# No matmuls of ones ahead of the first keys in a three-layer attention and expert kernel

## The edit

The 9 products of ones at the beginning are not issued. TensorE still waits for the tile of ones to be written, and then goes on to the first keys. The three later uses of the same helper stay.

```diff
-WARM_UP, KEEP_WARM = 9, 11
+KEEP_WARM = 11
...
             pe.wait_ge(S["ones_ok"], 1)
-            keep_warm(WARM_UP, 7)
             first_keys(0)
             first_keys(1)
```

## What the kernel has to compute

```python
def reference(x, ctx_768, ...):
    # x: (16, 64, 512), ctx_768: (16, 512, 384)
    x = x + cross_attention(layernorm(x), ctx_768, Wq, bq, Wk, bk, Wv, bv, Wo, bo)
    x = x + cos_attention_and_mlp(layernorm(x), W_Q, W_K, W_V, W_O, ln1, ln2, W1, b1, W2, b2)
    x = x + routed_experts(layernorm(x), router_w, router_b, weights1, bias1, weights2, bias2)
    return x

def cross_attention(x, y, ...):
    q = split_heads(x @ Wq + bq)                    # 16 heads of 32
    k = split_heads(y @ Wk + bk)                    # y @ Wk is what the first keys compute
    v = split_heads(y @ Wv + bv)
    weights = softmax(q @ k.T * scale)
    return join_heads(weights @ v) @ Wo + bo
```

## Baseline

| what | before |
|---|---|
| time, median of 3 runs (lowest to highest) | 189.71 us (188.93 to 195.31) |
| the profiled execution's own time | 188.19 us |
| span of its slowest core, core 3 | 186.2 us |
| spans of its 8 cores | 177.1 to 186.2 us |
| TensorE matmul busy | 169.9 us (91%), 1,256 instructions |
| VectorE, ScalarE, GpSimd busy | 112.7, 92.0, 114.8 us |
| products of ones, all four places | 11.2 us, 76 matmul instructions of 311 ns |
| chain that ended last, by engine | PE 45%, DVE 22%, POOL 13%, DMA 9%, ACT 5%, issue 4% |

### Its profile

The page is one execution under the profiler, slowest core; times in us unless marked ns, Lnnn a source line. Parts: engine busy times, 40 slices in busy tenths (PEclk is TensorE's granted clock), DMA queues, the critical chain, the costliest instruction groups (busy, mean ns, idle before and its releaser), DMA issues.

```text
span 186.1 us, 3160 instructions; the slowest of 8 cores (177.1 to 186.2 us)
## 1 busy us (share of the span) xinstructions
PE 169.9 (91%) x1256; PEld 138.3 (74%) x1256; DVE 112.7 (61%) x222; ACT 92.0 (49%) x146; POOL 114.8 (62%) x86
## 2 busy tenths in 40 slices
PE   7399999989998998897997999977899999999993
PEld 7278956867675888775987988965777788877772
DVE  0380774524557454899983324747929679779941
ACT  2420726243476348891277576975065677740000
POOL 0010892199225899004808999999597797999200
PEclk9999999999999999999999999999789999999999
DMA  4999999400515009319784399999998994000001
GB/s 128 256 310 294 299 325 348 178 0 4 185 48 190 35 7 324 127 21 370 289 308 166 104 340 342 310 340 326 340 391 299 373 282 169 0 0 4 0 0 56
DMA packets 7118, 36.68 MB, mean 197 GB/s; under 512 B 800, under 2 KB 1312, under 8 KB 3264
## 3 DMA queue, kind: packets, MB, share of 16 engines
q1 hardware_dynamic: 6672, 35.70, 56.0%
q10 hardware_dynamic: 432, 0.79, 1.4%
HBM read 36.22 MB, written 0.26 MB: 196 GB/s over the span
## 4 chain that ended last, share of the span: by engine, by line
PE 45%; DVE 22%; POOL 13%; DMA 9%; ACT 5%; issue 4%; DVEq 0%; POOLq 0%
PE psum L1065 13%; POOL split_arena L222 9%; DVE split_arena L472 8%; PE psum L794 6%; PE psum L796 5%; PE psum L795 5%; DMA plain_arena<-E 5%; DMA plain_arena<-ctxT 3%; DVE split_arena L760 2%; PE psum L861 2%; PE psum L873 2%; PE psum L822 2%; PE psum L827 2%; PE psum L828 2%; POOL split_arena L219 2%
## 5 line engine op out<-in xcount | busy, mean ns | idle before, releaser
L222 POOL TENSOR_TENSOR split_arena<-plain_arena,split_arena 128x512 fp32r<-128x512 f32 (+1 forms) x49 | 89.5, 1859 | 18.3 <-DVE plain_arena L637 11.5
L472 DVE TENSOR_TENSOR split_arena<-plain_arena,split_arena 128x512 fp32r<-128x512 f32 (+2 forms) x31 | 43.1, 1414 | 25.1 <-ACT split_arena L440 11.0
L794 PE MATMUL psum<-split_arena 128*128 128x512 f32 (+1 forms) x120 | 45.7, 381 | 2.7 <-DVE split_arena L472 1.2
L795 PE MATMUL psum<-split_arena 128*128 128x512 f32 (+1 forms) x120 | 43.4, 362 | 0.0
L796 PE MATMUL psum<-split_arena 128*128 128x512 f32 (+1 forms) x120 | 43.4, 362 | 0.0
L432 ACT CAST split_arena<-plain_arena 128x2048 fp32r<-128x2048 f32 x16 | 30.6, 1910 | 12.1 <-PE psum L1065 5.3
L794 PEld LDWEIGHTS psum<-split_arena 128*128 128x128 f32 x120 | 22.6, 188 | 11.5 <-issue 3.2
L796 PEld LDWEIGHTS psum<-split_arena 128*128 128x128 f32 x120 | 22.6, 189 | 3.7
L795 PEld LDWEIGHTS psum<-split_arena 128*128 128x128 f32 x120 | 22.7, 189 | 2.9
L1065 PE MATMUL psum<-split_arena 128*128 128x512 f32 x96 | 24.8, 414 | 0.0
L1065 PEld LDWEIGHTS psum<-split_arena 128*128 128x128 f32 x96 | 18.7, 198 | 4.7 <-issue 0.8
(11 more groups left out here) (118 smaller groups left out, 192.4 us busy)
## 6 DMA issues: line engine op xcount, KB each, us to landing
plain_arena<-E SPq DMA_DIRECT2D x16, 1024.0 KB, 9.1
plain_arena<-W SPq DMA_DIRECT2D x8, 1024.0 KB, 5.9
plain_arena<-WO SPq DMA_DIRECT2D x2, 1024.0 KB, 11.3
plain_arena<-WV SPq DMA_DIRECT2D x2, 1024.0 KB, 10.0
plain_arena<-ctxT SPq DMA_DIRECT2D x6, 256.0 KB, 9.9
plain_arena<-Wq SPq DMA_DIRECT2D x1, 1024.0 KB, 11.1
plain_arena<-Wo SPq DMA_DIRECT2D x1, 1024.0 KB, 15.2
plain_arena<-Wk ACTq DMA_DIRECT2D x3, 256.0 KB, 7.3
```

What stands on the lines that cost most here:

```text
L222: return g.tensor_tensor(dst, src, hi.bitcast(F32), ALU.subtract)
L472: return d.tensor_tensor(dst, src, hi.bitcast(F32), ALU.subtract)
L794: mm(dst, w[1], m[0], start=first, stop=False)
L795: mm(dst, w[0], m[1], start=False, stop=False)
```

## Forecast, written ahead of the run

The slowest core was to set the time, TensorE hardly waiting after the first keys: core 1 at 188.0 us, 1.8 us over core 3, taken as 1.2 us; 189.7 + 1.2 = 190.9 us, 8 in 10 between 189.2 and 192.9 us.

## On the chip

Slower: a run takes 0.63% more time than it did.

| what | before | after |
|---|---|---|
| first comparison, 22 executions each: median, lowest to highest | 188.81 us (185.24 to 195.31) | 188.44 us (186.65 to 189.38) |
| ratio of the first comparison | 1 | 1.0063, 95% interval 1.0032 to 1.0094 |
| second comparison, same chip, 22 and 12 executions: median | 188.80 us | 188.61 us |
| ratio of the second comparison | 1 | 1.0008, 95% interval 0.9971 to 1.0045 |
| span of the slowest core in the profiled execution | 186.2 us | 187.3 us |

No difference of 2% is to be seen; what there is lies between nothing and 0.6% by the two middle values, and up to 0.9% by the first interval.

A forecast was written before the change was run, and what follows sets the result against it.

The forecast's parts named there:

- the 1.2 us: Forecast net slowdown of the kernel, taken because later waits for weights may take up part of 1.8 us: 189.7 + 1.2 us.
- a computed 1.8 us: At the kernel's end, core 1 at 188.0 us was to stand this far over core 3 at 186.2 us.
- Taking the ones out brings nothing forward: At the beginning: ones run from 1.01 to 5.22 us while no data is there, so removing them gains nothing.
- Without the ones every core meets the keys at the lower clock: First keys: every core starts as core 3 did, 16 matmuls in 6.30 us, 0.39 us each, at 1.2 GHz.
- A core that was at full speed loses 2.67 us: First keys, 16 matmuls: 6.30 us in place of 3.63 us on a core at full speed from its first key.
- The core that ended last had nothing to lose: Core 3, slowest, got nothing from the ones in its first keys, so it was to stay at 186.2 us.
- Core 1, warm before and at 185.3 us, goes to 188.0 us at most and becomes the slowest, 1.2 us of which arrive: First-key loss of up to 2.67 us goes down the chain to core 1's end, 1.8 us over core 3; 1.2 us taken.
- TensorE might stay at the lower level through all 36 matmuls of the first keys: First keys: costs core 1 5.9 us, about 194.7 us of time; strongest way to over 2% slower, chance 0.11.

## Review

### Why the prediction was right, and where it was not

The prediction said 190.9 us on 189.7 us, a ratio of 1.006. The first comparison gave 1.0063 (1.0032 to 1.0094), the second, on one chip, 1.0008 (0.9971 to 1.0045). No difference of 2%, with a tendency to slower, was right; of the size of 1.2 us the first comparison says the same and the second almost nothing. The agreement with the first is partly luck: the 1.2 us were chosen below a computed 1.8 us, without a row for what is taken off, and that ratio rests on five executions of before. The 190.9 us themselves were not met: the median with the change was 188.44 us, because the start of 189.71 us was a median of three executions, and over 22 it was 188.81 us.

- **Taking the ones out brings nothing forward.** Right. The first keys wait for their data; they started at a mean of 6.7 us before and 6.5 us after.
- **Without the ones every core meets the keys at the lower clock.** Right. The first 12 matmuls took 4.18 to 5.26 us on all eight cores after the change, 2.86 to 5.28 us before. With 18 products of ones in place of 9, which ran until the keys came or at most 0.61 us short of them, they took 2.81 to 2.89 us on every core.
- **A core that was at full speed loses 2.67 us.** A little too much. From the first key to the query products the cores took 11.1 and 10.9 us in the mean in two profiles of the change and 8.7 us where all were at the full clock: 2.3 us. The prediction took one late core as the rule for all. It also read 0.39 us per matmul there as the pace of the lower clock, but that is the mean of 12 matmuls that took 5.28 us, 0.427 us apart but for the first group, and four that took 1.02 us. The clock rose between 8.7 and 13.2 us on the cores after the change.
- **The core that ended last had nothing to lose.** Right, and it is the main cause of the outcome. Cores 3 and 5, the slowest before at 186.2 and 186.1 us, had met their keys at the lower clock with the ones as well: the ones ended at 5.2 us, their data came 2.5 and 3.0 us later, and the 12 matmuls took 5.28 and 5.15 us. After the change the slowest was core 5 again, with 5.26 us. In a second profiled execution with the 9 ones at the beginning (it had ten more products later in the first keys) the two cores that met their keys at the full clock ended first and the six others after them. In 13 and 11 executions on one chip the first core to end lost 2.2 us and the last 0.4 us.
- **Core 1, warm before and at 185.3 us, goes to 188.0 us at most and becomes the slowest, 1.2 us of which arrive.** This is the step that failed. Core 1 did lose 2.1 us at the beginning (its query products started at 18.0 us, before 15.9 us), yet it ended at 185.4 us. The prediction carried the loss to the end as a fixed sum, with a deduction that it chose. A delay of all cores does go on to the end in part: 2.15 us of further products of ones put into the first keys made the kernel before 1.5 us slower (0.5 to 2.5 us). But for one core the way is no fixed sum: at the end of the MLP ScalarE does, in this order, a copy of expert weights, which waits for their transfer, and the MLP's last activations, on which the last down product waits, and this stage is long or short from core to core.

What was waited for in that stage, on core 1 before (us in total, times, longest):

```profile
PEld psum L794 <- DVE split_arena L472: 4.7, 1, 4.7
...
ACT split_arena L432 <- DMA plain_arena<-E: 2.5, 2, 2.2
```

and on core 2 before, which began the stage 0.6 us earlier:

```profile
PEld psum L794 <- DVE split_arena L472: 0.3, 1, 0.3
...
ACT split_arena L432 <- DMA plain_arena<-E: 0.3, 1, 0.3
```

ScalarE of core 1 waited 2.15 us for a transfer and so came to the activations (L437) at 119.81 us; on core 2 they began at 115.22 us:

```profile
118.01 1.90 ACT L432 CAST split_arena<-plain_arena 128x2048 fp32r<-128x2048 f32 x1 [2.15 <-DMA plain_arena<-E]
119.81 1.14 ACT L437 ACTIVATE plain_arena<-psum,bias_columns 128x128 f32<-128x128 f32 x4
```

From the end of the last MLP up product to the transposes behind the MLP core 1 took 14.5 us and core 2 took 7.9 us, although they had started that stretch at 115.55 and 114.93 us. After the change core 1 started it at 118.60 us, 3.0 us later, and took 11.5 us, 3.0 us less, of which 2.1 us are TensorE's shorter wait and 0.8 us its pace in the last down product. So it came to the transposes at 130.1 us where it had come at 130.0 us. The stage varies by more (7.9 to 14.7 us over the 64 core profiles of this study) than the change moves (2.3 us), and this decides together with the start which core ends last. Its mean was the same, 10.0 us before and 9.8 us after, so it gave back nothing on the whole; it reshuffled the cores.

The clock has a part in it too. While TensorE waits in that stage its clock may fall, and then the last down product, 24 matmuls, runs at the lower pace. Before the change, first on core 1 and then on core 2:

```profile
123.24 0.41 PE L795 MATMUL psum<-split_arena 128*128 128x256 f32 x1
123.45 0.41 PE L796 MATMUL psum<-split_arena 128*128 128x256 f32 x1
```

```profile
118.01 0.28 PE L795 MATMUL psum<-split_arena 128*128 128x256 f32 x1
118.13 0.28 PE L796 MATMUL psum<-split_arena 128*128 128x256 f32 x1
```

They run 0.21 us apart on core 1 and 0.12 us apart on core 2, 5.3 us and 3.0 us for all 24, and the granted clock of core 1 was 0.51 from 121.8 to 128.6 us. That is 2.3 us of the 6.6 us between the two cores.

In the mean over the eight cores of the two profiled executions the granted clock was the same, 0.9918 before and 0.9919 after, so the later falls explain no mean difference between these two. Over the 13 and 11 executions on one chip it was 0.9901 before and 0.9931 with the change, and 0.984 and 0.990 on the core that ended last. This holds falls at the beginning, which the record shows only where the ones had raised the clock before, as well as later ones, and without a profile the two cannot be told apart. So a rival stays open beside the main cause: that the last cores lost little because, with the change, their clock also fell for less time later on.

That TensorE might stay at the lower level through all 36 matmuls of the first keys, put at 5.9 us, didn't happen: on no core were they all at the lower pace, and the clock was up by 13.2 us. By the true distances, 0.427 and 0.227 us, it would have been 7.2 us.

The Trainium skill, "TensorE: Matmul & The Clock Gate", Part 1: The HAM clock gate, says that "the default state is throttled, and activity releases the throttle." The traces agree: without the ones every core began its keys 0.43 us apart and went on 0.23 us apart. The same part of the Trainium skill puts the cost of the ramp below 1% of a typical kernel's span; here it is 2.3 us on a core, 1.2% of 188 us, and 0.1 to 0.6% of the metric.

What stays open: how much of the 0.1 to 0.6% is real, what share the later falls of the clock have in it, and whether 18 products are truly better than 9 (ratios 0.9903 and 0.9961, both intervals just reaching 1); the stage behind the MLP took 1.2 and 1.8 us longer in their two profiles than in that of before. What makes the stage of the expert weights long on one core and short on its neighbour was read from the waits only, and not tried.

### What to carry to other kernels

Work that only raises TensorE's clock is sure of its worth only if it reaches up to the first real matmul, or nearly. Here 9 products that ended 2.5 to 3.0 us ahead of the data gave nothing on the two slowest cores. With waits of 1.7 to 1.9 us three cores of the same execution still met their keys at the full clock, and in another execution two cores did not after waits of 0.85 and 0.94 us. With 18 products, which left at most 0.61 us, the keys ran at full pace on all. When the metric is the slowest core, look at the change on the cores that end last: about 2.3 us lost at the beginning by the cores that had been at full pace became 0.4 us at the end. A ratio of half a per cent should be checked against which executions it compares, and with the spans of all cores beside it.

### What the runs showed of the hardware

- TensorE's clock can rise within the products of ones and fall again while it waits: in one execution with 9 products and a wait of 2.72 us, core 1 had the full clock up to about 7.5 us and half of it from 7.5 to 10.9 us.
- The wait alone does not tell the clock behind it. Behind 18 matmuls on ones that took 4.21 us, core 1 of one execution went on at the full pace after 1.93 us, and cores 2 and 6 of another at the lower pace after 0.85 and 0.94 us.
- A wait of 4.7 us in the middle of the kernel cost the clock as well (core 1 before): the 24 matmuls behind it took 5.3 us, with 3.0 us on a core that had waited 0.3 us.
- The granted clock of the profile reads 1.00 ahead of its first recorded change, also where matmuls run 0.43 us apart (before, core 3, 7.70 to 12.98 us); at the beginning of a kernel the distance between starts is the surer reading.
- The same first transfer lands at quite different times on the eight cores: the first keys started between 5.45 and 8.25 us before, and between 5.60 and 7.39 us after, in a program that is the same on all of them.
